# A decoder's fractal dimension computed in fewer small operations, with a new order of work on every engine

**Trace summary.** One profiled execution on the slowest core, in us unless ns is written; L12 is line 12 of the kernel. 1 busy time (PEld: TensorE's weight loads), 2 busy tenths in 40 slices (PEclk: granted clock), 3 DMA queues, 4 the chain that ended last, 5 costly groups with the idle time before them and its releaser, 6 DMA issues.

```text
span 265.0 us, 4370 instructions; the slowest of 8 cores (258.8 to 265.0 us)
## 1 busy us (share of the span) xinstructions
PE 220.0 (83%) x1641; PEld 139.2 (53%) x1641; DVE 154.3 (58%) x448; ACT 125.4 (47%) x295; POOL 46.8 (18%) x97
## 2 busy tenths in 40 slices
PE   8979898959977988949897789789752758799996
PEld 2645777734444545714544446455221223589996
DVE  2299798585376687200625875778884772834122
ACT  1132647762253412510525646553379999443331
POOL 6087962240000012100102002110000000000000
PEclk9997999996599979775999999999996795999999
DMA  6999980000000002595600000000000000000000
GB/s 141 265 353 314 337 313 7 1 0 0 2 0 0 4 0 88 179 242 176 109 2 0 1 4 0 2 0 2 0 0 2 0 0 4 0 0 2 0 2 20
DMA packets 7270, 17.06 MB, mean 64 GB/s; under 512 B 449, under 2 KB 5585, under 8 KB 6865
## 3 DMA queue, kind: packets, MB, share of 16 engines
q1 hardware_dynamic: 7250, 16.79, 21.1%
HBM read 13.51 MB, written 3.28 MB: 63 GB/s over the span
## 4 chain that ended last, share of the span: by engine, by line
PE 51%; DVE 24%; ACT 17%; DMA 3%; issue 3%; POOL 0%; SPq 0%; DVEq 0%; ACTq 0%; POOLq 0%
DVE hs L1052 6%; PE own L682 6%; PE core L694 5%; PE core L520 5%; PE core L501 4%; PE core L511 4%; PE aside L2034 3%; DMA sx<-shift 3%; PE core L2100 3%; DVE x_all L1155 3%; PE own L540 3%; DVE pT L1029 3%; ACT sx L1430 2%; ACT L121 2%; PE aside L2041 2%
## 5 line engine op out<-in xcount | busy, mean ns | idle before, releaser
L1694 POOL TENSOR_TENSOR rs<-mv,minus_half 128x1 f32<-128x1 f32 (+1 forms) x27 | 15.3, 568 | 147.2 <-DVE mv L955 95.7
L1052 DVE TENSOR_REDUCE hs<-core 128x8 f32<-128x1024 f32 x20 | 24.3, 1215 | 24.0 <-PE core L511 23.9
L520 PE MATMUL core<-first,pT 128*128 128x128 f32 x160 | 24.6, 287 | 7.1 <-DVE pT L1029 5.8
L2041 PE MATMUL aside<-warm 128*128 128x512 bf16 x73 | 26.3, 452 | 0.0
L1430 ACT ACTIVATE sx<-core 128x512 f32<-128x512 f32 x40 | 23.1, 603 | 6.1 <-PE core L520 5.9
L520 PEld LDWEIGHTS core<-first,pT 128*128 128x128 f32 x160 | 18.0, 145 | 12.9 <-DVE pT L1029 8.9
L540 PE MATMUL own<-sx,v 128*32 128x128 f32 x384 | 18.8, 280 | 2.1 <-DVE v L1233 2.1
L1700 POOL TENSOR_TENSOR kX<-qk,first 128x512 f32<-128x512 f32 x10 | 10.7, 1068 | 42.7 <-ACT qk L1401 34.0
L1389 ACT COPY xnT<-own 128x128 f32<-128x128 f32 (+1 forms) x24 | 6.0, 258 | 25.6 <-PE own L413 20.3
L540 PEld LDWEIGHTS own<-sx,v 128*32 128x32 f32 x384 | 12.7, 110 | 9.1 <-issue 5.6
L1155 DVE SCALAR_TENSOR_TENSOR x_all<-core,gate,x_all 128x128 f32<-128x128 f32 x32 | 10.9, 347 | 10.7 <-PE core L694 10.3
(11 more groups left out here) (313 smaller groups left out, 444.2 us busy)
## 6 DMA issues: line engine op xcount, KB each, us to landing
later<-in_later SPq DMA_DIRECT2D x1, 2916.0 KB, 21.5
later<-in_later SPq DMA_DIRECT2D x1, 2052.0 KB, 27.5
later<-in_later SPq DMA_DIRECT2D x1, 2048.0 KB, 32.2
sx<-shift SPq DMA_DIRECT2D x8, 256.0 KB, 5.5
shift<-sx SPq DMA_DIRECT2D x2, 768.0 KB, 5.3
shift<-pT SPq DMA_DIRECT2D x2, 768.0 KB, 4.2
blocks<-in_blocks SPq DMA_DIRECT2D x2, 576.0 KB, 10.5
stages<-in_stages SPq DMA_DIRECT2D x2, 512.0 KB, 13.5
```

Of the source, the lines that this page charges most:

```text
L520: last = nc.tensor.transpose(out, rows, ident)
L1052: last = nc.vector.tensor_reduce(hs[u][:, heads], by_head(core[:, half * HALF:half * HALF + HALF], HEADS // 2), AX, ALU.max, negate=True)
L2041: nc.tensor.matmul(aside[:, :], warm[:, 0:128], warm[:, :], start=True, stop=True)
```

**Starting point.**

| | before |
|---|---|
| time, median of 3 runs | 266.13 us |
| the profiled execution | 266.89 us |
| its span on the slowest core (core 0) | 265.0 us |
| spans of the 8 cores | 258.8 to 265.0 us |
| granted TensorE clock, mean of the cores | 0.909 to 0.922 |
| PE / DVE / ACT / POOL busy | 83% / 58% / 47% / 18% |
| chain that ended last | PE 51%, DVE 24%, ACT 17%, DMA 3%, issue 3% |

**Reference program.**

```python
def _fractal_dimension(x):
    s = x.reshape(-1)
    sn = (s - s.min()) / (s.max() - s.min() + 1e-10)
    counts = []
    for sc in (2, 4, 8, 16, 32):
        blk = sn[:sc * sc]
        counts.append(jnp.maximum(jnp.sum(blk > blk.mean()).astype(jnp.float32), 1.0))
    lx = jnp.log(jnp.array([2.0, 4.0, 8.0, 16.0, 32.0], dtype=jnp.float32))
    ly = jnp.log(jnp.stack(counts))
    ...
    return jnp.clip(-num / den, 1.0, 2.0)

def _wave_filter(D, d):
    k = jnp.fft.fftfreq(d).astype(jnp.float32)
    ka = jnp.abs(k) + 1e-08
    omega = 1.0 + 0.2 * D
    a = 1.0 + 0.5 * D
    b = 0.1 * D
    real = jnp.sin(omega * D + a * ka)
    phase = omega * D - ka + b * ka ** 2
    return real * jnp.exp(1j * phase)
```

**Change tried.** Epsilon enters the norm of the head rows through two constant columns behind the statistics instead of an addition on GpSimd. Both phases become one multiply-add of D with per-frequency columns and one of q = 1 + 0.2 D with D; the turn (pi minus the phase, pi/2 minus the phase) moves into scale and bias of ScalarE's sine. The product of the two sines goes into the scaling of the basis. The order strings of all engines are new; the string of TensorE has 96 late filler products (program 9) where it had 73.

```diff
--- before
+++ after
@@ ORDER (the digits are programs: 0 to 2 the lanes, then the side programs of each engine) @@
     "tensor":
-        "...921710760170161709650101010101799099010000091901090101111000090910101101011101001011111090199910"
...
+        "...03333133300113012011021121203142114171431a207120270177016"
+        "051611707769010101990170717070100000109100011911100009109101101101109910110011071911917090999000"
...
@@ -1802,7 +1802,7 @@
                 taken[0] += n
                 return fractal_tile[0:rows, at:at + n]
 
-            head_n, head_stats, head_mv, head_r = (small(HEAD_ROWS, n) for n in (DIM, 6, 2, 2))
+            head_n, head_stats, head_mv, head_r = (small(HEAD_ROWS, n) for n in (DIM, 9, 2, 1))
             sums, shares, means, boxes, counted = (small(HEAD_ROWS, N_SCALES) for _ in range(5))
             above = [small(HEAD_ROWS, n) for n in widths]
             totals, logs = (small(128, N_SCALES) for _ in range(2))
@@ -1821,6 +1821,8 @@
                 for u in LANE_RANGE:
                     nc.gpsimd.memset(stats[u][:, 6:8], 0.0)
                     last = nc.gpsimd.memset(stats[u][:, 8:9], DIM * EPS_LN)
+                nc.gpsimd.memset(head_stats[:, 6:8], 0.0)
+                last = nc.gpsimd.memset(head_stats[:, 8:9], DIM * EPS_LN)
                 last.then_inc(tiles_clear, 1)
                 pool.wait_ge(tiles_clear, 1)
                 for u in LANE_RANGE:
@@ -1889,9 +1891,7 @@
 
                 def fractal():
                     pool.wait_ge(vector_side, 1)
-                    nc.gpsimd.tensor_scalar(head_r[:, 0:1], head_mv[:, 1:2], EPS_LN, None, ALU.add).then_inc(pool_side, 1)
-                    pool.wait_ge(pool_side, 1)
-                    nc.gpsimd.tensor_tensor(head_r[:, 1:2], head_r[:, 0:1], minus_half[0:HEAD_ROWS, :], ALU.pow)\
+                    nc.gpsimd.tensor_tensor(head_r[:, 0:1], head_mv[:, 1:2], minus_half[0:HEAD_ROWS, :], ALU.pow)\
                         .then_inc(pool_side, 1)
                     yield
 
@@ -2158,11 +2158,11 @@
                 def fractal():
                     dve.wait_ge(x_done[HEAD_LANE], 1)
                     head = x_all[0:HEAD_ROWS, HEAD_LANE * DIM:(HEAD_LANE + 1) * DIM]
-                    yield from v.after(nc.vector.bn_stats(head_stats, head))
+                    yield from v.after(nc.vector.bn_stats(head_stats[:, 0:6], head))
                     nc.vector.bn_aggr(head_mv, head_stats).then_inc(vector_side, 1)
                     yield
-                    dve.wait_ge(pool_side, 2)
-                    yield from v.after(nc.vector.tensor_scalar(head_n, head, head_mv[:, 0:1], head_r[:, 1:2],
+                    dve.wait_ge(pool_side, 1)
+                    yield from v.after(nc.vector.tensor_scalar(head_n, head, head_mv[:, 0:1], head_r[:, 0:1],
                                                                ALU.subtract, ALU.mult))
                     for i, n in enumerate(widths):
                         last = nc.vector.tensor_reduce(sums[:, i:i + 1], head_n[:, 0:n], AX, ALU.add)
@@ -2187,25 +2187,16 @@
                     dve.wait_ge(scalar_side, 1)
                     yield from v.after(nc.vector.tensor_tensor(logs, logs, field("slope"), ALU.mult))
                     yield from v.after(nc.vector.tensor_reduce(fr[:, 11:12], logs, AX, ALU.add))
-                    D, wD, a, b, t, u = (fr[:, i:i + 1] for i in range(6))
-                    ka, ka2 = field("freq"), field("freq_sq")
+                    D, q, t, u = (fr[:, i:i + 1] for i in range(4))
                     yield from v.after(nc.vector.tensor_scalar(D, fr[:, 11:12], 1.0, 2.0, ALU.max, ALU.min))
-                    nc.vector.tensor_scalar(a, D, 0.5, 1.0, ALU.mult, ALU.add)
-                    nc.vector.tensor_scalar(b, D, 0.1, None, ALU.mult)
-                    yield from v.after(nc.vector.tensor_scalar(wD, D, 0.2, 1.0, ALU.mult, ALU.add))
-                    nc.vector.tensor_tensor(t, a, ka, ALU.mult)
-                    nc.vector.tensor_tensor(u, b, ka2, ALU.mult)
-                    yield from v.after(nc.vector.tensor_tensor(wD, wD, D, ALU.mult))
-                    nc.vector.tensor_tensor(t, t, wD, ALU.add)
-                    yield from v.after(nc.vector.tensor_tensor(u, u, ka, ALU.subtract))
-                    nc.vector.tensor_scalar(fr[:, 6:7], t, -1.0, float(np.pi), ALU.mult, ALU.add)
-                    yield from v.after(nc.vector.tensor_tensor(u, u, wD, ALU.add))
-                    nc.vector.tensor_scalar(fr[:, 7:8], u, -1.0, float(np.pi / 2), ALU.mult, ALU.add)\
-                        .then_inc(vector_side, 1)
+                    nc.vector.tensor_scalar(q, D, 0.2, 1.0, ALU.mult, ALU.add)
+                    nc.vector.tensor_scalar(t, D, field("half_freq"), field("freq"), ALU.mult, ALU.add)
+                    yield from v.after(nc.vector.tensor_scalar(u, D, field("tenth_freq_sq"), field("freq"), ALU.mult, ALU.subtract))
+                    nc.vector.tensor_scalar(fr[:, 6:7], q, D, t, ALU.mult, ALU.add)
+                    nc.vector.tensor_scalar(fr[:, 7:8], q, D, u, ALU.mult, ALU.add).then_inc(vector_side, 1)
                     yield
                     dve.wait_ge(scalar_side, 2)
-                    yield from v.after(nc.vector.tensor_tensor(fr[:, 10:11], fr[:, 8:9], fr[:, 9:10], ALU.mult))
-                    nc.vector.tensor_scalar(filtered_basis, field("dft"), fr[:, 10:11], None, ALU.mult)\
+                    nc.vector.tensor_scalar(filtered_basis, field("dft"), fr[:, 8:9], fr[:, 9:10], ALU.mult, ALU.mult)\
                         .then_inc(vector_side, 1)
                     yield
                     dve.wait_ge(tensor_side, 3)
@@ -2245,8 +2236,8 @@
                     yield
                     tables.use(SINE)
                     act.wait_ge(vector_side, 6)
-                    nc.scalar.activation(fr[:, 8:9], fr[:, 6:7], ACT.Sin)
-                    nc.scalar.activation(fr[:, 9:10], fr[:, 7:8], ACT.Sin).then_inc(scalar_side, 1)
+                    nc.scalar.activation(fr[:, 8:9], fr[:, 6:7], ACT.Sin, scale=-1.0, bias=field("pi"))
+                    nc.scalar.activation(fr[:, 9:10], fr[:, 7:8], ACT.Sin, scale=-1.0, bias=field("half_pi")).then_inc(scalar_side, 1)
                     tables.use(EXP_LN)
                     yield
 
@@ -2332,7 +2323,8 @@
         "rope_cosT": cos, "rope_sinT": sin,
         "decay": np.where(t[None, :] >= t[:, None], 0.9 ** np.maximum(t[None, :] - t[:, None], 0), 0.0),
         "dft": basis,
-        "freq": ka[:, None], "freq_sq": (ka * ka)[:, None],
+        "freq": ka[:, None], "half_freq": 0.5 * ka[:, None], "tenth_freq_sq": np.float32(0.1) * (ka * ka)[:, None],
+        "pi": np.full((128, 1), np.pi), "half_pi": np.full((128, 1), np.pi / 2),
         "slope": np.tile(slope_weights()[None, :], (128, 1)),
         "count_rows": head_rows,
         "mean_weights": head_rows / counts,
```

More of the change, by code:

```diff
@@ L69 @@
     "gpsimd":
-        "210077371762676341477730603207211500110101010100110101010011",
+        "210077626731631077377347670022141500110101010010110011010011",
     "sync":
-        "00001111201",
+        "02000111101",
     "tensor":
-        "888888888888888888888888888801200000210280001100010008112131020110121112a32103323134714017432120"
-        "921710760170161709650101010101799099010000091901090101111000090910101101011101001011111090199910"
-        "000000019199091111111001000101009901001111000090190110111101110091010019090990110111111710707079"
@@ L77 @@
-        "901991001009991000010100010111110701111701099997919991991199999999999099000909000099999090999999"
-        "091101101010101010001010001001001101011111111101111111",
-    "vector":
[L80 to L84, removed]
+        "88888888888888882088100020102080820801100003133300113012011021121203142114171431a207120270177016"
@@ new lines @@
+        "051611707769010101990170717070100000109100011911100009109101101101109910110011071911917090999000"
+        "000001910909111111100100099909090900000001990111111199019111101191001000010010919999990910101110"
+        "119910100000001010100091990190111111199911011991099999911911999999999909000999990909990909999909"
+        "99099909999900900111010100101010100101000101011011111111110111111991",
+    "vector":
+        "010221120002282812828000808088181010110120202020204240412122402111741112166316066600606616506566"
+        "116661610010100001011110100001110101000000101000011001000101001101110101010110111010111110101111"
+        "000000000011111000000011110000101101100101100000101101010101001001000000010101011101010010001011"
+        "111011111001101101111010111111101000001100000000000000101001100100100101110110111010111101111101"
+        "1101101111101111",
@@ L85 @@
     "scalar":
-        "012000000021310121112331333616550632201514505001410410110550011000001011101010111001000010011110"
-        "111011000000001101101110011001011011110550050501001101100101101101005105010010510001000001001110"
-        "1011010101111101000101010101010011111011111",
```

(3 more changed lines are left out.)

**Forecast.** The prediction took latency as the bound, the batch waiting for circ from a chain of tiny dependent operations. Savings of 0.23, 1.6 and 0.17 us sum to 2.0, with the order even: 264.1 us, within 261.2 to 267.0.

**Outcome.** The edit cost 1.6% of the run time.

The changed kernel takes 269.95 us (median of 4 executions, 268.43 to 270.03) where the kernel before takes 266.0 us (4 executions, 265.17 to 266.31). The ratio is 1.0155, with a 95% interval of 1.0095 to 1.0216: slower by about 1.5%. Some executions run with one die at a lower clock, and all ratios leave these out. The profiled execution took 270.01 us.

A forecast was written before the change was run, and what follows sets the result against it.

The forecast's parts named there:

- I take this as even, with a spread of one to two microseconds: New order on every engine, 23 more late fillers, weight lifting moved behind the chain: no net gain or loss claimed.
- In front of its last product TensorE stood idle for 2.14 us: Wait before the last product of the chain to circ: time cut there counts as kernel time up to about this.
- From the clamp to the first sine, 1.6 us go: Phase arithmetic in the chain to circ: 2.54 us, including a 1.03 us waiting operation, shrinks to an estimated 0.9.
- The addition of epsilon, 0.23 us: GpSimd's addition in the last part of the chain to circ: removing it was to save 0.23 us.
- The bias and scale in the sines cost nothing; the product of the two sines is 0.17 us: Sines in the chain to circ: bias and scale add no time, and dropping the product saves 0.17 us.
- I count nothing: Low clock behind the chain, 0.61 from 60 to 66 us: a shorter lull might soften it, credited with no gain.
- The strongest way to the other side: Layer 1's chain: moved products and fillers at half clock cost about 3 us against 2 saved, 267.1 us; slower 0.22.

**Why the prediction was wrong.**

The forecast was 264.1 us, with a range of 261.2 to 267.0, from a chain 2.0 us shorter and a new order counted as even. Measured were 269.95 us, 1.55% above the kernel before.

**The main cause: the new order of work costs more than the arithmetic gives.** With the new arithmetic in the old order the kernel took 263.2 us, ratio 0.9896. With the old arithmetic in the new order it took 271.4 us, ratio 1.0175. Both together: 1.0155. So the order costs about 2.6% (1.0155 / 0.9896), some 7 us.

**The step that failed: "I take this as even, with a spread of one to two microseconds".** The profiled executions show where the order costs, when the changed kernel is set beside the same arithmetic in the old order (that one's fastest execution, 261.8 us). The mean span of the cores grew by 4.2 us (258.4 to 262.7), that of the slowest core by 8.2 (259.9 to 268.1). On the slowest cores 3.9 us of it lie ahead of the statistics of the head rows, 5.3 in the segment that ends with the first scores of layer 2, and the rest gives 1.0 back. So about half is paid by every core, and about half comes from cores that part, in a metric that takes the slowest of eight.

The parting sits in one place. Behind the 64 position products of layer 2 (L483) TensorE stands idle for 2.44 us, the clock falls to half in it, and on the two slowest cores it stays there for 20.5 us of products that are all on the chain: 19.6 us from the transposition to the scores on the slowest core, against 13.0 us on the fastest. Eight fillers in this idle stretch brought the longest passage through the segment from 46.6 to 43.6 us, the spread of the cores from 10.7 to 4.7 us and the kernel to 267.5 us, ratio 1.0044 (0.9991 to 1.0098). That gives back about 1.1 of the 1.55%, and it is the only part of the loss that a run took back by itself. The order behind the filter matrix brings it with it: with only that part new, five of eight cores took 46.6 us or more for the segment that the other three did in 40.0 to 42.4. The kernel before had one such core too, of eight. Why some cores stay at half clock three times as long as others is open.

By the Trainium skill, page "TensorE: Matmul & The Clock Gate", section "HAM oscillation — how this bites in real kernels", a kernel whose TensorE waits between groups of matmuls lets the clock be gated back to half, and the next group begins slow. This trace agrees in kind: idle 2.44 us, and a granted clock of 0.50 in the products behind it. The waits in that page's example are longer, about 3 to 5 us.

**"In front of its last product TensorE stood idle for 2.14 us", so a gain of 2.0 us fits in.** The 2.14 us are the idle time of the weight loads. The matmuls stood idle for 1.75 us (timeline of core 0, kernel before), so even on paper the last 0.25 us had no room:

```profile
59.25 0.49 PE L2084 MATMUL core<-first,fractal_tile 128*128 128x128 f32 x2 [1.75 <-DVE fractal_tile L2208]
```

**"From the clamp to the first sine, 1.6 us go": nearly so in the new order, not in the old one.** In the new order the distance fell from 2.54 to 1.31 us, 0.4 us less than forecast. In the old order it stayed at 2.52 us. The phases were ready, but ScalarE had a copy to do first, which hung through TensorE on a norm (L948). This norm had become the operation that ran beside GpSimd's key spreading: 0.83 us instead of 0.34. Before, the tensor-by-tensor operation had paid for that, with 1.03 us. The forecast took the 1.03 us as removed when it was handed to the next in line, and it looked at one engine's chain where the order of another decided. In the new order the chain did get shorter behind the clamp, but it had lost 1.0 us ahead of it: 8.2 us from the statistics to the clamp, where it took 7.3 before. By the Trainium skill, page "SBUF — State Buffer", section "🔬 SBUF: two separate sides", VectorE and GpSimd share one pair of ports under an exclusive lock, which a VectorE instruction needs when it has two inputs in SBUF or runs in a two-port mode, and the one that comes second waits until the other's instruction is done. The trace agrees on the ends: L948 on VectorE ended at 57.50 us, L1700 on GpSimd at 57.42. That L948 runs in such a mode is not shown.

**"The addition of epsilon, 0.23 us".** It was gone, and in the old order the norm of the head rows came 0.3 us sooner behind their statistics (1.15 us, was 1.48). But the chain waited for TensorE's products further on: at the clamp it stood at 7.3 us behind the statistics, as before, and with the arithmetic alone the statistics-to-matrix time was 11.2 us, as before, to the tenth.

**"The bias and scale in the sines cost nothing; the product of the two sines is 0.17 us".** The sines took 0.29 and 0.28 us where they had taken 0.20 and 0.19, and the scaling with two columns 0.35 instead of 0.29. From the start of the first sine to the start of the scaling it took 0.51 us, and 0.52 before. So dropping the product gave nothing there.

**The gain of the arithmetic came another way, and that its total was near the forecast is luck.** The forecast of 264.1 us lies close to the 263.2 us of the arithmetic alone, but the chain did not shorten by 2 us; it did not shorten at all. In the new order it did shorten, by 1.4 us (12.4 to 11.0 from the statistics to the matrix), and there no gain in time is shown (1.0175 and 1.0155). The time of the old order came from a higher clock behind the matrix: 12.7 us from there to the first scores of layer 1, not 14.3, and 40.8 us in the long segment behind, not 43.5. The kernel before, unchanged but for seven fillers in the lull ahead of the matrix, gained in the same two segments (12.9 and 41.9 us) and came to 264.9 us, ratio 0.9954. In the first of the two segments the clock is the whole of it: the stretch at half clock was 10.2 us on every core before and 6.8 or 3.4 us in both of these kernels, and cores with the same stretch took the same time in both (13.4 to 13.5 us, and 12.0 to 12.3). Why the arithmetic got the short stretch on more cores than the fillers did is open. "I count nothing" for a shorter lull was a step that missed as well.

**The strongest way to the other side** was fillers and moved products at half clock in layer 1. In the profiled execution of the changed kernel that did not happen (1.00 from 60 to 72 us on its slowest core, and 2.4 us gained in the mean); the loss came ahead of it and 40 us later. With the old arithmetic in the new order it did happen on three of eight cores: 10.2 us at half clock, and 16.5 us to the first scores of layer 1 where the others took 11.9.

**What to carry to other kernels.**

A change that comes with a new order of all work is two changes; time them apart, since here one gave 1.0% and the other took 2.6%. An operation that pays for a wait is not worth its duration: ask which instruction stands behind it on its engine and on the engine that it feeds, and whether that one will pay instead. In a program that runs on eight cores and is judged by the slowest, look for the stretch in which the cores part. Here it was an idle stretch of TensorE ahead of a long row of products on the chain, and filling it with work that nobody waits for was worth about as much (1.1%) as the arithmetic alone (1.0%). And a chain that got shorter is not yet a kernel that got faster: here the arithmetic gained 1.0% in the order in which the chain kept its length, and nothing that could be shown in the order in which it shrank by 1.4 us.

**What the runs showed of the hardware.**

- TensorE stayed at half clock while it was busy: on the slowest core of the changed kernel it was busy 6.00 of 6.00 us from 116 to 122 us and again from 122 to 128 us, at a clock of 0.50 and 0.51, with products of 32 rows by 64 columns (L483) and of 128 by 128 (L501). On another core the same program was back at full clock after 6.8 us.
- A scalar column read from a tile made a small VectorE operation longer: one column of output took 0.27 us with two column operands (L2193 to L2196 in the changed kernel) and 0.15 us with two constants (L2191, L2192). On ScalarE a sine of one column took 0.30 us with scale and a bias column and 0.20 us without.
- With the arithmetic alone, a two-column operation on one column was not lengthened beside GpSimd's spreading (L2196: 0.26 us, 0.27 elsewhere), while the 128-column norm was (0.83 us instead of 0.34), as a tensor-by-tensor operation on one column had been before (1.03 us instead of 0.15).
